# Rescheduling the routed experts of an attention and mixture-of-experts layer

## The edit

Plain and normalised rows lie side by side in one DRAM array of 512 columns, and each group of 128 tokens is gathered with one transfer of both; GpSimd no longer doubles the plain row (VectorE does so in the residual), and the bias is halved once at the start. The totals in the hidden products stand at 14 places that are counted in single products of `k` instead of 12 places between pairs; in exchange three totals instead of five are done before that, in the last output products (`COUNT_AT`). VectorE's loop over the rounds becomes straight code. The one-hot thirds are made two before the first residual and one after the second, and TensorE takes each third at a place of its own. Two output products share one PSUM bank, in three banks, so that six are open at a time, and residual buffers go from 2 to 4. The transposes for the next expert stand after the last output matmul (7, 7) instead of at (7, 1). The first count waits for the scores' load alone. The diff, cut:

```diff
-        x1_rows, xh_rows, sc_rows = tokens(x1_d), tokens(xh_d), tokens(scores)
+        x1_rows, xh_rows, sc_rows = tokens(joint[:, 0:D]), tokens(joint[:, D:2 * D]), tokens(scores)
...
-        yb = sb("e_yb", [P, 2, D])
-        stats = sb("e_stats", [P, 2, 6])
-        mv = sb("e_mv", [P, 2, 2])
-        ve = sb("e_ve", [P, 2])
-        rs = sb("e_rs", [P, 2])
-        shift = sb("e_shift", [P, 2])
+        yb = sb("e_yb", [P, 4, D])
+        stats = sb("e_stats", [P, 4, 6])
+        mv = sb("e_mv", [P, 4, 2])
+        ve = sb("e_ve", [P, 4])
+        rs = sb("e_rs", [P, 4])
+        shift = sb("e_shift", [P, 4])
...
-        NOP = 3
-        op = [pb(f"e_op{i}", [P, D]) for i in range(NOP)]
-
+        op_bank = [pb(f"e_op{i}", [P, 2, D]) for i in range(3)]
+        op = [op_bank[i][:, j, :] for i, j in ((0, 0), (0, 1), (1, 0), (1, 1), (2, 0), (2, 1), (0, 0), (1, 0))]
+        OP_READ_AT = (2, 2, 4, 4, 6, 6, 7, 8)
+        OP_FREE_AT = (0, 0, 0, 0, 0, 0, 2, 4)
...
-        N_LD = 5
+        N_LD = 4
         STEPS = 10
-        UNROLL = 3
         HOT = 3
-
-        TIES_AT, OFFSETS_AT, IDS_AT = (0, 1), (0, FT - 1), 4
-
-        COUNT_AT = [(5, FT - 1), (6, FT // 2 - 1), (6, FT - 1), (7, FT // 2 - 1), (7, FT - 1)]
-        TURN_AT = FT - 3
-        TOTAL_AT = [n for n in range(2 * FT) if n % 4 != 3]
-        AHEAD = len(COUNT_AT) - 1
-        TOTAL_AT = TOTAL_AT[:ROUNDS_R - AHEAD]
-        NEXT_AT = (7, 1)
+        AHEAD = 3
+
+        TIES_AT, OFFSETS_AT = (0, 2), (1, 1)
+        LIST_AT = [(3, 1), (4, 1), (5, 3)]
+
+        COUNT_AT = [(5, 7), (6, 5), (7, 5)]
+        TURN_AT = FT - 2
+        TOTAL_AT = [3, 5, 7, 10, 12, 14, 17, 19, 21, 23, 25, 27, 29, 31]
+        NEXT_AT = (7, 7)
+        AFFINE_AT = 5
...
-            sp.dma_start(sc[:, :, :], scores.rearrange("(l c) e -> l c e", l=P)).then_inc(s_ld, 16)
+            sp.dma_start(sc[:, :, :], scores.rearrange("(l c) e -> l c e", l=P)).then_inc(s_sc, 16)
...
-            def gather_norm(e, par, q):
+            pool.wait_ge(s_ld, 16 * N_LD)
+            g.tensor_scalar(b2_sb[:, :, :], b2_sb[:, :, :], 0.5, None, ALU.mult).then_inc(s_half, 1)
+
+            def gather(e, par, q):
...
-                    g.indirect_dma_start(rows[:, par, c, D:2 * D], None, xh_d,
+                    g.indirect_dma_start(rows[:, par, c, :], None, joint_d,
                                          bass.IndirectOffsetOnAxis(ap=idx[:, par, c:c + 1], axis=0)).then_inc(s_gat[par][q], 16)
 
-            def gather_rows(e, par):
-                for c in range(TT):
-                    g.indirect_dma_start(rows[:, par, c, 0:D], None, x1_d,
-                                         bass.IndirectOffsetOnAxis(ap=idx[:, par, c:c + 1], axis=0)).then_inc(s_gx[par], 16)
-
             def prepare(e, par, c):
 
+                x1 = rows[:, par, c, 0:D]
+                if c % 4 == 0:
+                    pool.wait_ge(s_gat[par][c // 4], 64 * half(e, par))
+                    pool.nop(nofuse=True)
+                g.tensor_tensor(x1, x1, b2_sb[:, bass.ds(e, 1), :].rearrange("p o d -> p (o d)"), ALU.add).then_inc(s_pre2, 1)
...
             def first():
-                gather_norm(0, 0, 0)
-                gather_norm(0, 0, 1)
-                gather_rows(0, 0)
+                gather(0, 0, 0)
+                gather(0, 0, 1)
+                pool.wait_ge(s_half, 1)
 
             def expert(e, par, route_next):
                 for c in range(TT):
                     prepare(e, par, c)
-                finish(e, par, route_next)
+                finish(e, par, 0)
+                finish(e, par, 1)
+                scatter(e, par, 0)
                 if route_next:
-                    gather_rows(e + 1, 1 - par)
+                    gather(e + 1, 1 - par, 0)
+                    for c in range(2, TT):
+                        finish(e, par, c)
+                    gather(e + 1, 1 - par, 1)
+                    for c in range(1, TT):
+                        scatter(e, par, c)
+                else:
+                    for c in range(2, TT):
+                        finish(e, par, c)
+                        scatter(e, par, c - 1)
+                    scatter(e, par, TT - 1)
...
-            def list_ids(r):
-                for h in range(HOT):
-                    pe.wait_ge(s_hot, HOT * r + h + 1)
-                    for c in range(h * COLS // HOT, (h + 1) * COLS // HOT):
-                        last = nc.tensor.matmul(idx_ps, hot_p[:, c, :], ids[:, c].rearrange("p a t -> p (a t)"),
-                                                start=(c == 0), stop=(c == COLS - 1))
-                last.then_inc(s_idp, 1)
+            def list_ids(r, h):
+                pe.wait_ge(s_hot, HOT * r + h + 1)
+                for c in range(h * COLS // HOT, (h + 1) * COLS // HOT):
+                    last = nc.tensor.matmul(idx_ps, hot_p[:, c, :], ids[:, c].rearrange("p a t -> p (a t)"),
+                                            start=(c == 0), stop=(c == COLS - 1))
+                if h == HOT - 1:
+                    last.then_inc(s_idp, 1)
...
-                list_ids(0)
-                for n in range(AHEAD + 1):
+                for h in range(HOT):
+                    list_ids(0, h)
+                for n in range(AHEAD):
...
-                    last.then_inc(s_hp, 1)
+                        if k == KH - 1:
+                            last.then_inc(s_hp, 1)
+                        if route_next and KH * n + k in TOTAL_AT:
+                            total(e + 1, AHEAD + TOTAL_AT.index(KH * n + k))
                     if n == TURN_AT:
                         turn_rows(e, par, 1, half(e, par))
-                    if route_next and n in TOTAL_AT:
-                        total(e + 1, AHEAD + 1 + TOTAL_AT.index(n))
...
-                    pe.wait_ge(s_y, done(TT * e + c - NOP + 1 if c >= NOP else TT * e))
+                    pe.wait_ge(s_y, done(TT * e + OP_FREE_AT[c]))
                     for f in range(FT):
-                        last = nc.tensor.matmul(op[c % NOP][:, :], h1[:, f, c * P:(c + 1) * P], w2_sb[:, par, f, :],
+                        last = nc.tensor.matmul(op[c], h1[:, f, c * P:(c + 1) * P], w2_sb[:, par, f, :],
...
-                            if (c, f) == (IDS_AT, FT - 1):
-                                list_ids(e + 1)
+                            if (c, f) in LIST_AT:
+                                list_ids(e + 1, LIST_AT.index((c, f)))
...
-                    if route_next and c == NEXT_AT[0]:
+                    if route_next and c == AFFINE_AT:
...
-                b = c % 2
-                dve.wait_ge(s_op, done(n + 1))
+                b = c % 4
+                dve.wait_ge(s_op, done(TT * e + OP_READ_AT[c]))
                 dve.wait_ge(s_pre2, n + 1)
-                if c >= 2:
-                    dve.wait_ge(s_fin, n - 1)
-                V.tensor_tensor(yb[:, b], op[c % NOP][:, :], rows[:, par, c, 0:D], ALU.add).then_inc(s_y, 1)
+                if c >= 4:
+                    dve.wait_ge(s_fin, n - 3)
+                V.scalar_tensor_tensor(out=yb[:, b], in0=rows[:, par, c, 0:D], scalar=2.0, in1=op[c],
+                                       op0=ALU.mult, op1=ALU.add).then_inc(s_y, 1)
...
-                dve.nop(nofuse=True)
-                with dve.Fori(0, (ROUNDS_R - AHEAD) // UNROLL) as i:
-                    for u in range(UNROLL):
-                        n = UNROLL * i + AHEAD + 1 + u
-                        count(r, n)
-                        keep(r, n - 1)
-                        judge(r, n)
+                for n in range(AHEAD + 1, COUNTS):
+                    count(r, n)
+                    keep(r, n - 1)
+                    judge(r, n)
...
-                dve.wait_ge(s_ld, 16 * N_LD)
+                dve.wait_ge(s_sc, 16)
...
                     find_ties(r)
-                if route_next:
                     select(r)
                     slots(r)
-                for c in range(TT):
-                    if route_next and IDS_AT - HOT < c <= IDS_AT:
-                        one_hot(r, c - IDS_AT + HOT - 1)
-                    if more(e) and c in (6, 7):
-                        turn(r + 1, 2 * c - 11)
-                    residual(e, par, c)
-                    if route_next and c == IDS_AT:
-                        token_ids(r, 1 - par)
-
-                    if more(e):
-                        if c == 4:
-                            start_count(r + 1)
-                        if c == 5:
-                            sign(r + 1)
-                            count(r + 1, 1)
-                        if c == 6:
-                            turn(r + 1, 2)
+                if route_next:
+                    one_hot(r, 0)
+                    one_hot(r, 1)
+                residual(e, par, 0)
+                residual(e, par, 1)
+                if route_next:
+                    one_hot(r, 2)
+                residual(e, par, 2)
+                if route_next:
+                    token_ids(r, 1 - par)
+                if more(e):
```

(56 more changed lines are left out.)

## The program it belongs to

```python
for e in range(E):                       # E = 8, C = T // E = 1024
    s = jnp.where(taken, -jnp.inf, scores[:, e])
    _, idx = jax.lax.top_k(s, C)
    taken = taken.at[idx].set(True)
...
h = layer_norm(routed, ln_g, ln_b)
h = gelu(einsum('ecd,edf->ecf', h, w1) + b1)     # 256 -> 1024
h = einsum('ecf,efd->ecd', h, w2) + b2           # 1024 -> 256
out = routed + h                                 # routed = x of the expert's tokens
...
x = _layernorm(x + out)                          # for a routed row: layernorm(2 x + h)
```

## The kernel as it stood

| what | value |
|---|---|
| time, median of 3 runs (lowest to highest) | 1969.01 us (1967.02 to 1969.33) |
| the profiled execution's own time / its span | 1967.1 us / 1965.3 us |
| TensorE busy over the span | 1572.3 us (80%) |
| VectorE, ScalarE, GpSimd busy | 1276.8, 801.2, 1154.7 us |
| first hidden product of the first expert starts | 1365.5 us |
| transposes for the next expert start at | 1512.18, 1591.74, 1666.85, 1744.60, 1819.62, 1893.60 us |
| hidden products, 512 matmul records | 245.7 us, 621 ns each |
| output products, 1024 matmul records | 246.9 us, 401 ns each |
| `e_ht` (L1796, the affine of ScalarE), 1440 to 1900 us | 26 times, 768 ns each |
| TensorE's wait for `e_ht`, 1440 to 1900 us | 3.1 us, 6 times |

### Its profile

One profiled execution on the slowest core, in us unless ns is written; L12 is line 12 of the kernel. 1 busy time (PEld: TensorE's weight loads), 2 busy tenths in 40 slices (PEclk: granted clock), 3 DMA queues, 4 the chain that ended last, 5 costly groups with the idle time before them and its releaser, 6 DMA issues. The chain is left out here.

```text
span 1965.3 us, 59121 instructions
## 1 busy us (share of the span) xinstructions
PE 1572.3 (80%) x22400; PEld 1163.4 (59%) x22400; DVE 1276.8 (65%) x3941; ACT 801.2 (41%) x1727; POOL 1154.7 (59%) x1528
## 2 busy tenths in 40 slices
PE   3678798888887888888988977813888988888987
PEld 1466676766666666666766766611546546456465
DVE  3465775776866856867867767746756667667631
ACT  1444455555545545645645544510231221321321
POOL 8445746756746647557567463613466566576575
PEclk9888988888888888989989887855999999999999
DMA  1223233224233333333333333231030230221210
GB/s 39 79 81 83 83 96 95 85 77 119 86 81 101 97 86 92 105 83 90 105 86 89 98 87 92 79 134 41 6 105 33 75 107 24 83 76 50 89 58 29
DMA packets 125506, 157.33 MB, mean 80 GB/s; under 512 B 33840, under 2 KB 100416, under 8 KB 123072
## 3 DMA queue, kind: packets, MB, share of 16 engines
q1 hardware_dynamic: 116032, 128.65, 22.6%
q0 software_dynamic: 9216, 25.18, 3.9%
HBM read 86.36 MB, written 50.59 MB: 70 GB/s over the span
## 5 line engine op out<-in xcount | busy, mean ns | idle before, releaser
L1098 POOL TENSOR_TENSOR FS<-S,frow 32x512 f32<-32x512 f32 x256 | 301.7, 1178 | 202.2 <-DVE S L1293 164.8
L1293 DVE TENSOR_TENSOR S<-s,FS 32x512 f32<-32x512 f32 x256 | 175.7, 686 | 114.5 <-PE s L624 109.7
L1754 PE MATMUL e_hp<-e_ht,e_w_sb 128*128 128x512 f32 x512 | 245.7, 621 | 4.8 <-ACT e_ht L1796 4.0
L1766 PE MATMUL e_op<-e_w_sb,e_h 128*128 128x256 f32 x1024 | 246.9, 401 | 0.0
L1105 POOL TENSOR_TENSOR rs<-ve,mhalf 128x1 f32<-128x1 f32 x192 | 105.4, 549 | 239.4 <-DVE ve L1313 228.4
L1766 PEld LDWEIGHTS e_op<-e_w_sb,e_h 128*128 128x128 f32 x1024 | 201.7, 201 | 33.8 <-issue 3.8
L1069 POOL TENSOR_TENSOR rn<-ssq,mhalf 128x32 f32<-128x32 f32 x32 | 179.7, 5614 | 23.2 <-DVE ssq L1169 23.1
L1805 ACT ACTIVATE e_h<-e_hp,e_b_sb 128x512 f32<-128x512 f32 x128 | 87.9, 687 | 166.6 <-PE e_hp L1754 166.6
L1818 ACT ACTIVATE e_fin<-e_yb,e_shift,e_rs 128x256 f32<-128x256 f32 x64 | 38.4, 600 | 271.6 <-POOL e_shift L1663 271.6
L1754 PEld LDWEIGHTS e_hp<-e_ht,e_w_sb 128*128 128x128 f32 x512 | 92.0, 194 | 95.1 <-issue 94.8
L485 PE MATMUL ring<-w_kv,xr 128*128 128x512 f32 x256 | 119.8, 612 | 18.9 <-DVE w_o L1158 18.3
(11 more groups left out here) (213 smaller groups left out, 3496.8 us busy)
## 6 DMA issues: line engine op xcount, KB each, us to landing
p_d<-stage SPq DMA_DIRECT2D x16, 1024.0 KB, 5.2
PB<-p_d SPq DMA_DIRECT2D x256, 64.0 KB
e_w_sb<-in_L_ffn_w SPq DMA_DIRECT2D x16, 1024.0 KB, 8.0
xr<-in_xt SPq DMA_DIRECT2D x32, 256.0 KB, 3.4
bd<-kc SPq DMA_DIRECT2D x256, 32.0 KB, 2.0
LL<-kq SPq DMA_DIRECT2D x256, 32.0 KB, 2.0
xg<-in_xt SPq DMA_DIRECT2D x32, 256.0 KB, 4.0
inverse_d<-stage SPq DMA_DIRECT2D x32, 256.0 KB, 3.2
```

The costliest lines, as they stand in the source:

```text
L1098: g_.tensor_tensor(FS[own, :, :], st, frow[own, m % 2, :, c].unsqueeze(2).to_broadcast([32, 32, 16]), ALU.mult).then_inc(s_fs, 1)
L1293: last = TT_(st, gn, fs, ALU.add)
L1754: last = nc.tensor.matmul(hp[n % 2][:, :], w1_sb[:, par, k, f * P:(f + 1) * P], ht[:, k, th * 512:(th + 1) * 512], start=(k == 0), stop=(k ...
L1766: last = nc.tensor.matmul(op[c % NOP][:, :], h1[:, f, c * P:(c + 1) * P], w2_sb[:, par, f, :], start=(f == 0), stop=(f == FT - 1))
```

## On the chip

New time over old: 0.9656, so faster.

The changed kernel takes 1903.42 us (median of 4 runs, 1901.64 to 1907.6) against 1969.17 us for the kernel before (4 runs, 1967.02 to 1972.25). The ratio is 0.9656, 95% interval 0.9627 to 0.9685: 66 us faster. I had forecast 1933 us with a range of 1920 to 1949, so the direction was right and the size far too small.

A forecast was written before the change was run, and what follows sets the result against it. TensorE was taken to set the pace in the experts' part. 5.2 us per expert, cut to 4.5, times seven gave 31 us; 7 us ahead of the first expert made 38, rounded down a little: 1933 us, range 1920 to 1949.

The forecast's parts named there:

- nearly all on the path: Experts' part: TensorE's waits of 5.0, 2.7 and 1.2 us per expert were said to lie on the path setting the end.
- off the path: Experts' part: GpSimd's eight fewer gathers and eight fewer adds per expert were said not to affect the time.
- Counts: TensorE's wait for VectorE's counts in the experts: 1 us of 5.0 per expert would remain, 4.0 gained.
- One-hot thirds: TensorE's wait for the one-hot tiles of the listing: 0.7 us of 2.7 per expert would remain, 2.0 gained.
- Rows: TensorE's wait for gathered rows at the transposes, now at the last product's end: would go, 1.2 us per expert gained.
- The step for ties: The tie step moves closer behind the last count: 0.5 us per expert lost.
- ScalarE's affine behind the transposes: No longer hidden by six products; its wait would grow from 0.5 to about 2 us per expert, 1.5 lost.
- some will reappear: Discount on the experts' sum for returning waits: 5.2 us per expert cut to 4.5.
- Ahead of the first expert: Serial routing before the first expert: earlier scores and shorter rounds would together save 7 us.
- The scores' earlier start: Ahead of the first expert: the scores no longer wait 2.9 us behind the bias load.
- the faster rounds: VectorE's rounds ahead of the first expert, unrolled: 12 rounds would each get 0.33 us shorter.
- unrolled code keeps its pace without stalling: Opposes the strongest other side: VectorE's unrolled rounds stall on instruction loading, staying over 2 us; slower had chance 0.03.

## Afterwards

### Why the prediction fell short

The main cause of the measured outcome is that GpSimd gathers the next expert's rows 6.7 us sooner, so that TensorE no longer has to wait for them. From the matmul of `offsets` (TensorE's last part in the routing ahead of the listing of the tokens) to the next expert's transposes the kernel before took 31.2 to 31.5 us in each of seven experts, and the changed kernel 25.4 to 25.8 us with four matmuls (1.8 us) more in it; the first gather came 24.6 to 24.8 and 18.0 us after that matmul. Of these 6.7 us 2.0 come from VectorE, which has the token numbers after 17.0 instead of 19.0 us, and 4.7 from GpSimd, which now finishes two tiles and scatters one before it gathers. With equal work the shorter stretch is about 7.5 of the 9.3 us per expert; about 1.9 us lie between the transposes and the next `offsets`, where TensorE waits less for counts. In TensorE's own account the 64.8 us by which the seven experts got shorter are 45.8 us less idle time (67.6 to 21.8 us) and 19.0 us less busy time for the same matmuls (463.7 to 444.8 us).

- **The step that failed: TensorE's waits were added up as if TensorE alone set the pace, and GpSimd's part was put at nothing.** The prediction held the waits for "nearly all on the path" and GpSimd's fewer gathers and adds for "off the path". In the kernel before, GpSimd finished five tiles and scattered four before it gathered, and the chain of waits ran through it, beside TensorE's wait for the one-hot tiles. With that wait of TensorE filled with useless matmuls, the stretch of 31.2 to 31.5 us stayed as it was: 19.2 us of waiting for the one-hot tiles went, the wait for rows rose from 8.4 to 24.5 us, and the kernel was 0.5% slower. With two tiles' finish and two scatters put back ahead of the gather in the changed kernel, the stretch took 30.8 to 31.8 us again, and 41.5 of the 64.8 us were lost. So when the rows come sooner, all that TensorE lost in this stretch goes at once, the slow products in it too, and an expert got 9.3 us shorter where the sum had 4.5 us. How much the fewer gathers and adds themselves bring was not tried.
- **A wait was priced at its own length.** The sum had no term for the clock. With only the listing's wait of 2.7 us put back into the changed kernel, the seven experts took 23.8 us more; in five of them the products behind the wait were slow, which cost 1.7 to 2.8 us each time, 10.5 us together. With that wait then filled by six useless matmuls per expert, no product behind it was slow and the seven experts took 10.2 us less again, with more work done. In the kernel before, the sign stood in the profile: sixteen product records took 6.15 us behind the wait and take 3.70 us elsewhere, and the granted clock was 0.95 on average, between 1.0 (2.4 GHz) and 0.5 (1.2 GHz). Read as the half that it loses, 0.05 is a tenth of the time at 1.2 GHz. About 16 of the 19.0 us are such products, 2.3 us per expert (an estimate from the records), but in that kernel they lay in the stretch that the gather set, so the clock alone would have given nothing there. The Trainium skill, "TensorE: Matmul & The Clock Gate", section "What's actually happening", says the same of the clock's direction as these traces: the throttled clock is the resting state and activity releases it. By that rule a removed wait is worth its length and part of the slow stretch behind it. This case agrees where TensorE set the pace, with the 10.5 us on top of the waits; where the gather set it, filling the wait gave nothing.
- **The idle time was forecast well, then rounded down.** The terms were 5.2 us per expert, cut to 4.5 for safety; 6.5 was measured. Counts: 4.0 forecast, 4.0 measured (4.9 to 1.0; the 5.0 that the forecast started from is 30.9 us over six experts, which is 5.15). One-hot thirds: 2.0 forecast, 2.7 measured, as no wait is left. Rows: 1.2 and 1.2. The step for ties: 0.5 lost forecast, 0.1 measured. ScalarE's affine behind the transposes: 1.5 lost forecast; 0.9 measured, 1.1 with the one wait that is put down to issue. A discount of 0.7 us times seven for "some will reappear" had no row behind it. Of the 4.8 us per expert that the forecast fell short, 2.7 are the shorter busy time, 1.3 the idle time and 0.7 the discount.
- **Ahead of the first expert, 7 us were forecast and 2.9 measured.** The scores' earlier start and the faster rounds came as forecast (the rounds alone written out gave 4.1 us there), but one judging step took 3.47 instead of 0.22 us while GpSimd halved the biases in the new operation. With that operation on ScalarE the step took 0.22 us and the stretch fell by 3.3 us, to 63.5 us. The prediction read the new operation in the diff and gave it no price.
- **What was right:** TensorE sets the pace in the changed kernel and between the transposes and the next `offsets`, the loop's overhead is most of a round's excess (2.16 against 1.84 us), and unrolled code keeps its pace without stalling. Written out alone in the kernel before it made it 1% faster.

The parts don't add up one by one: the unrolled rounds are worth 19 us alone, the listing's place 24 to 30 us and the gather's place 42 to 47 us when taken back, more together than the 66 us of the whole change. The listing's and the gather's place act on the same stretch, from `offsets` to the transposes, and slow products follow most of the waits that return (five of seven with the early listing). That the new storing of rows side by side slows attention was not shown: attention ended 3.1 us later in the profile after, but profiles of the same kind of storing scatter by more than that.

### What to carry to other kernels

Where TensorE sets the pace, read its busy time and granted clock beside its waits: the same number of matmul records with more busy time is a second gain behind the waits, to be priced from the slow group that follows one. Before a wait is taken out, follow the chain of waits through the in-order engine that feeds the next consumer; if its chain is as long, the wait only moves, as here to the gathered rows, and slow matmuls in its shadow cost nothing either. A stretch that has the same length in every expert, and keeps it when its inside changes, is set from outside. Price every new one-off operation by what runs beside it.

### What the runs showed of the hardware

- More work can be faster: six extra products per expert in a wait of 2.7 us made the kernel 0.9% faster, at a granted clock of 0.99 instead of 0.97.
- A wait of TensorE of only 2.75 us, after 14 us of unbroken products and 1.2 us of the listing's small matmuls, had a stretch at the lower of its two levels (1.2 GHz) behind it, and so had the like waits (2.6 to 2.8 us) of all seven experts; in the changed kernel with the listing asked for early it was five of seven waits of 2.7 us. The changed kernel waits 1.7 to 2.0 us for ScalarE's affine (`e_ht`) ahead of each of the next seven experts: five times the clock stayed at 1.00 behind it, and twice eight records took 5.4 us instead of 3.70 us.
- VectorE and GpSimd delay each other. GpSimd's `e_shift` took 3.04 us beside VectorE's one-hot third and 0.27 us otherwise; VectorE's 1-element step took 3.47 us beside GpSimd's halving of 128 x 2048, recorded as 5.37 us. The Trainium skill, "SBUF — State Buffer", section "SBUF: two separate sides", calls the port pair that the two share an exclusive lock that is held for a whole instruction while the other engine is blocked. The traces agree that the other one stands still, and moving the halving to ScalarE removed it; the step went on 1.7 us before the recorded end of the halving, and GpSimd's recorded spans are rough.
